# Attention stage: values ahead of the scores, turned maxima in other banks, and scores with masked keys as the stationary operand

### Which function is being tuned?

```python
def _mha(x, W_in, b_in, W_out, b_out, mask):     # x: 64 windows x 128 x 128
    q, k, v = jnp.split(x @ W_in.T + b_in, 3, axis=-1)   # then split into 16 heads of 8
    scores = jnp.einsum('bhqd,bhkd->bhqk', q, k) * scale + mask
    a = jax.nn.softmax(scores, axis=-1)
    o = jnp.einsum('bhqk,bhkd->bhqd', a, v).transpose(0, 2, 1, 3).reshape(B, T, D)
    return o @ W_out.T + b_out
```

### What was edited?

The scores took the keys as they are as the stationary operand and four masked copies of the queries, written by ScalarE, as the moving one. Now GpSimd writes four masked copies of the keys, exact (`kf`), these are stationary, and the queries move unmasked (`q32`). `values` and the output projection come ahead of the scores. The turned maxima lie in the projection's bank, the turned outputs in that of the values, the projected output `Y` in the first bank of the maxima's scores, with the waits to match.

```diff
-        qx = [st(f"qx{i}", [P, J, P]) for i in range(RING)]
+        q32 = [st(f"q32{i}", [P, P]) for i in range(RING)]
+        kf = [st(f"kf{i}", [P, J, P]) for i in range(RING)]
...
-        TR, TO, Y = psum[4][:, 0:P], psum[5][:, 0:P], psum[6][:, 3 * P:4 * P]
+        TR, TO, Y = PJ[:, 3 * P:4 * P], OB[:, 0:P], psum[4][:, 0:P]
...
-            def max_scores(u, r, g):
+            def max_scores(u, r, g, y):
                 if g == 0:
                     pe.wait_ge(q_ready, u + 1)
                     pe.wait_ge(kx_ready, u + 1)
-                    wait(pe, mxT_ready, u)
-                elif g == 1:
-                    wait(pe, onT_ready, u - 4)
-                else:
+                elif g >= 2:
                     pe.wait_ge(m_read, G * u + g - 1)
+                    if g == 2:
+                        wait(pe, y_read, y)
...
             def turn_max(u, b):
                 pe.wait_ge(m_read, G * u + G)
+                wait(pe, mxT_ready, u)
...
             def scores(u, r):
-                for g in range(G):
-                    wait(pe, exp_done, 2 * (u - 1) + 1 + g // 2)
-                    rows = slice(g * QUAD, (g + 1) * QUAD)
-                    pe.matmul(S[:, g * 512:(g + 1) * 512], kT[r][rows, :], qx[r][rows].rearrange("p j q -> p (j q)"),
-                              start=True, stop=False)
+                pe.wait_ge(kf_ready, u + 1)
+                wait(pe, exp_done, 2 * u)
+                for j in range(J):
+                    for g in range(G):
+                        rows = slice(g * QUAD, (g + 1) * QUAD)
+                        pe.matmul(S[:, g * 512 + j * P:g * 512 + (j + 1) * P], kf[r][rows, j, :], q32[r][rows, :],
+                                  start=j == 0, stop=False)
...
             def values(u, b, r):
                 wait(pe, on_ready, u)
+                wait(pe, onT_ready, u - 1)
...
-            def turn_back(u, maxima):
+            def turn_back(u):
                 pe.wait_ge(on_ready, u + 1)
                 wait(pe, onT_ready, u)
-                pe.wait_ge(m_read, G * maxima)
...
-            def out_project(w, i):
+            def out_project(w, i, maxima):
                 pe.wait_ge(onT_ready, 2 * w + 2)
+                pe.wait_ge(m_read, maxima)
...
                     maximum(0)
                     maximum(1)
+                    if there(u - 2, UNITS):
+                        values(u - 2, b, (r - 2) % RING)
+                    if b == 1 and there(w - 2):
+                        out_project(w - 2, i, G * (u + 1) + 1 if next_one else G * UNITS)
                     if here:
                         scores(u, r)
-                    if there(u - 2, UNITS):
-                        values(u - 2, b, (r - 2) % RING)
                     maximum(2)
                     maximum(3)
                     if here:
                         shift(u, b)
                         mask()
+                    if there(u - 2, UNITS):
+                        turn_sums(u - 2)
+                    if there(u - 3, UNITS):
+                        turn_back(u - 3)
                     if there(u + 3, UNITS):
                         project(u + 3, 1 - b, i if b else 1 - i)
...
                     if next_one:
-                        turn_max(u + 1, 1 - b)
-                    if there(u - 3, UNITS):
-                        turn_back(u - 3, u + 2 if next_one else UNITS)
-                    if b == 1 and there(w - 2):
                         if not there(u + 3, UNITS):
                             pe.wait_ge(v_ready, UNITS)
-                        out_project(w - 2, i)
-                    if there(u - 2, UNITS):
-                        turn_sums(u - 2)
+                        turn_max(u + 1, 1 - b)
...
-            def read_qkv(u, b, r, w):
+            def read_qkv(u, b, r):
                 act.wait_ge(qkv_done, u + 1)
                 wait(act, s_done, G * (u - 3))
-                wait(act, y_read, w)
+                wait(act, mxT_ready, u - 1)
...
-                for j in range(J):
-                    last = act.activation(qx[r][:, j, :], PJ[:, 0:P], ACT.Identity, bias=bqs[b][:, j:j + 1],
-                                          scale=cst[:, C_MQ + j:C_MQ + j + 1])
-                last.then_inc(q_ready, 1)
+                act.activation(q32[r][:], PJ[:, 0:P], ACT.Identity, bias=bqs[b][:, J:J + 1],
+                               scale=cst[:, C_SC:C_SC + 1]).then_inc(q_ready, 1)
...
+            def mask_keys_exact(u, r):
+                wait(pool, s_done, G * (u - 3))
+                pool.tensor_tensor(kf[r][:], kT[r][:].unsqueeze(1).to_broadcast([P, J, P]),
+                                   cst[:, C_MK:C_MK + J].unsqueeze(2).to_broadcast([P, J, P]), ALU.mult).then_inc(kf_ready, 1)
```

More of the change, by code:

```diff
@@ L294, in build @@
         qkv_done, k_ready, q_ready, v_ready = sem("qkv_done"), sem("k_ready"), sem("q_ready"), sem("v_ready")
-        kx_ready, m_done, m_read = sem("kx_ready"), sem("m_done"), sem("m_read")
+        kx_ready, kf_ready, m_done, m_read = sem("kx_ready"), sem("kf_ready"), sem("m_done"), sem("m_read")
         mT_done, mxT_ready = sem("mT_done"), sem("mxT_ready")
@@ L532, in maximum @@
                         if next_one:
-                            max_scores(u + 1, (r + 1) % RING, g)
+                            max_scores(u + 1, (r + 1) % RING, g, w - 1 if b else w - 2)
                     maximum(0)
                     maximum(1)
+                    if there(u - 2, UNITS):
+                        values(u - 2, b, (r - 2) % RING)
+                    if b == 1 and there(w - 2):
+                        out_project(w - 2, i, G * (u + 1) + 1 if next_one else G * UNITS)
                     if here:
                         scores(u, r)
-                    if there(u - 2, UNITS):
-                        values(u - 2, b, (r - 2) % RING)
                     maximum(2)
@@ L820, in steps @@
                     if there(u + 3, UNITS):
-                        read_qkv(u + 3, 1 - b, (r + 3) % RING, w - 2 + b)
-                        read_values(u + 3, (r + 3) % RING)
+                        read_qkv(u + 3, 1 - b, (r + 3) % RING)
                     if there(u - 1, UNITS):
                         read_sums(u - 1)
+                    if there(u + 3, UNITS):
+                        read_values(u + 3, (r + 3) % RING)
                     if i == 0 and b == 0 and c is not None:
@@ L1208, in steps @@
                         fused_stats(w - 3)
+                    if b == 1 and there(w - 2):
+                        fuse(w - 2)
                     if b == 1 and there(w - 3):
@@ L1217, in steps @@
                         reduce_max(u + 1, 1 - b, 3)
-                        read_max(u + 1, 1 - b)
                     if there(u - 3, UNITS):
                         copy_back(u - 3, (r - 3) % RING, w - 3 + b)
-                    if b == 1 and there(w - 2):
-                        fuse(w - 2)
                     if there(u - 2, UNITS):
                         normalise(u - 2)
+                    if next_one:
+                        read_max(u + 1, 1 - b)
                     if isinstance(w, int):
@@ L1414, in mask_keys @@
                 pool.wait_ge(k_ready, u + 1)
-                wait(pool, m_done, 2 * (u - 3))
+                wait(pool, m_done, G * (u - 3))
                 pool.tensor_tensor(kx[r][:], kT[r][:].unsqueeze(1).to_broadcast([P, J, P]),
@@ L1441, in linear_consts @@
                 if n in (2, 5, 7):
-                    pool.wait_ge(kx_ready, n + 3)
+                    pool.wait_ge(kf_ready, n + 3)
                 if n == 2:
@@ L1476, in steps @@
                         outer_norm(w - 3)
+                    if there(u + 2, UNITS):
+                        mask_keys_exact(u + 2, (r + 2) % RING)
                     if isinstance(w, int):
```

### Where does the old version spend its time?

How to read it: one execution, slowest core, us unless ns; L and a number is a source line. 1 busy time by engine, 2 the same in 40 slices (tenths; PEclk the granted TensorE clock), 3 DMA queues, 4 the chain that set the end, 5 groups by cost and what they waited for, 6 DMA issues and landing times.

```text
span 1490.0 us, 43046 instructions
## 1 busy us (share of the span) xinstructions
PE 1392.3 (93%) x13530; PEld 985.6 (66%) x13530; DVE 1154.2 (77%) x2839; ACT 1080.0 (72%) x2411; POOL 918.2 (62%) x1422
## 2 busy tenths in 40 slices
PE   6999999999999999999886999999997999999996
PEld 4666666666666666666553666666665888888885
DVE  5788787878887887878695999999995666676663
ACT  4888888888888888887553556655655777777774
POOL 2656565666656565656787899999982343444343
PEclk9999999999999999999997999999998999999999
DMA  3100000000000000000000000000000000000000
GB/s 97 64 15 11 14 11 14 11 11 14 11 14 11 14 11 14 11 14 4 1 0 1 1 2 0 0 0 0 0 1 2 8 7 14 14 14 7 14 14 22
DMA packets 32823, 18.02 MB, mean 12 GB/s; under 512 B 3600, under 2 KB 31376, under 8 KB 32784
## 3 DMA queue, kind: packets, MB, share of 16 engines
q1 hardware_dynamic: 31776, 17.07, 3.9%
q10 hardware_dynamic: 1008, 0.46, 0.1%
HBM read 13.33 MB, written 4.19 MB: 12 GB/s over the span
## 4 chain that ended last, share of the span: by engine, by line
PE 67%; DVE 18%; POOL 5%; issue 5%; ACT 2%; POOLq 2%; DVEq 1%; DMA 0%; ACTq 0%
PE bank L666 22%; PE bank L460 9%; PE bank L431 7%; PE bank L419 7%; DVE bank L1279 5%; DVE prod L1270 4%; PE bank L404 4%; PE bank L440 3%; PE bank L449 3%; DVE kvl L1260 2%; PE bank L424 2%; PE bank L406 2%; PE bank L405 2%; DVE mxT L1100 2%; POOL rs L1387 2%
## 5 line engine op out<-in xcount | busy, mean ns | idle before, releaser
L1094 DVE TENSOR_REDUCE m<-bank 128x4 f32<-128x512 f32 x512 | 328.6, 683 | 54.6 <-PE bank L419 46.1
L794 ACT ACTIVATE probs<-bank 128x1024 f32<-128x1024 f32 x256 | 248.2, 1022 | 43.3 <-PE bank L449 40.5
L1416 POOL TENSOR_TENSOR kx<-kT,cst 128x512 fp32r<-128x512 f32 x128 | 133.3, 1041 | 164.6 <-ACT kT L773 149.0
L776 ACT ACTIVATE qx<-bank,bqs,cst 128x128 f32<-128x128 f32 x512 | 194.2, 478 | 0.0
L1539 POOL TENSOR_TENSOR hal<-gated,hah 128x512 fp32r<-128x512 f32 x64 | 82.0, 1292 | 180.0 <-ACT hah L977 180.0
L460 PEld LDWEIGHTS bank<-probs,vz 128*32 128x32 f32 x4096 | 104.0, 109 | 96.7 <-DVE on L1109 51.2
L1503 POOL TENSOR_TENSOR kv<-va,phi 128x1152 f32<-128x1152 f32 x64 | 157.3, 2458 | 8.0 <-DVE phi L1253 8.0
L419 PE MATMUL bank<-kx,qr 32*128 32x512 f32 x512 | 138.0, 496 | 22.5 <-DVE mxT L1100 20.0
L431 PE MATMUL bank<-qx,kT 32*128 32x512 f32 x1024 | 154.8, 617 | 0.0
L986 ACT ACTIVATE hid<-bank,scol 128x512 f32<-128x512 f32 x128 | 88.4, 691 | 86.3 <-PE bank L666 86.1
L460 PE MATMUL bank<-probs,vz 128*32 128x128 f32 x4096 | 138.4, 276 | 0.7 <-DVE on L1109 0.7
(11 more groups left out here) (199 smaller groups left out, 3811.4 us busy)
## 6 DMA issues: line engine op xcount, KB each, us to landing
xTw<-in_xT SPq DMA_DIRECT2D x64, 64.0 KB, 1.8
X<-in_x SPq DMA_DIRECT2D x64, 64.0 KB, 1.8
out_y<-X SPq DMA_DIRECT2D x16, 256.0 KB, 2.3
w<-in_h1T SPq DMA_DIRECT2D x1, 1024.0 KB, 8.2
w<-in_h2T SPq DMA_DIRECT2D x1, 1024.0 KB, 10.4
cst<-in_cst SPq DMA_DIRECT2D x1, 392.0 KB, 3.7
w<-in_w3T SPq DMA_DIRECT2D x1, 256.0 KB, 2.9
w<-in_w1T SPq DMA_DIRECT2D x1, 256.0 KB, 3.2
```

The lines of the kernel that those rows point to most:

```text
L776: last = act.activation(qx[r][:, j, :], PJ[:, 0:P], ACT.Identity, bias=bqs[b][:, j:j + 1], scale=cst[:, C_MQ + j:C_MQ + j + 1])
L794: act.activation(probs[b][:, 2 * half:2 * half + 2].rearrange("p g j q -> p (g j q)"), S[:, half * 1024:(half + 1) * 1024], ACT.Exp).then_ ...
L1094: dve.tensor_reduce(m32[b][:, g, 0:J], M[:, g % 2 * 512:(g % 2 + 1) * 512].rearrange("p (j k) -> p j k", k=P), AX.X, ALU.max, negate=True) ...
L1416: pool.tensor_tensor(kx[r][:], kT[r][:].unsqueeze(1).to_broadcast([P, J, P]), cst[:, C_MK:C_MK + J].unsqueeze(2).to_broadcast([P, J, P]), ...
```

### What were the times without the change?

| | |
|---|---|
| time, median of 3 runs | 1494.08 us (1493.26 to 1495.72) |
| the profiled execution, and its span | 1491.93 us, 1490.0 us |
| busy over the span: PE, PEld, DVE, ACT, POOL | 1392.3, 985.6, 1154.2, 1080.0, 918.2 us |
| busy in 150 to 650 us (attention alone, 93 units): PE, PEld, DVE, ACT, POOL | 486.67, 332.59, 402.51, 427.87, 303.03 us |
| granted TensorE clock in 150 to 650 us | 1.00 |
| ScalarE, the four masked copies of the queries (L776), mean of one | 478 ns |
| ScalarE, the rounded queries (L774), mean of one | 461 ns |
| GpSimd, the masked keys (L1416), mean of one | 1041 ns |
| output projection, every second unit, in the chain of waits (L480, L481) | 0.37 and 0.22 us |
| projection of a unit, in the chain of waits (L404, L405, L406) | 0.42, 0.22 and 0.22 us |

### Faster or slower?

New time over old: 0.9685, so faster.

The kernel after takes 1447.1 us (median of 4 runs, 1446.45 to 1448.06), the kernel before 1493.67 us (4 runs beside it): a ratio of 0.9685, with a 95% interval from 0.9672 to 0.9699. It is faster by 47 us.

A forecast was written before the change was run, and what follows sets the result against it. The prediction took TensorE as the limit in attention (busy 486.67 of 500 us) and summed 1494 - 30 (wait removed) + 15 (weight loads) = 1479 us, with a range of 1462 to 1522 us 8 times in 10.

The forecast's parts named there:

- The wait for the copy of the turned maxima: Attention, one unit in two: TensorE's wait for VectorE's 0.44 us copy goes, gaining 0.47 us over 64 windows, 30 us.
- The step that failed: Attention units: the first's loss, about 0.47 us, was measured against the second with output projection (0.37 + 0.22 us).
- The price of 32 weight loads: TensorE's scores: 32 weight loads of 128 columns instead of 8 cost 0.12 us more per unit, 15 us lost.
- loads of different row groups overlap: TensorE's scores: eight loads in four row groups start within about 0.3 us, though one takes 184 ns, so they overlap.
- The strongest way to slower: TensorE's scores: loads stay 43 ns apart, 32 take 1.38 us, 0.5 us more; 64 us in all, about 1528 us.
- ScalarE and GpSimd: Per unit ScalarE loses three 478 ns copies and GpSimd gains a 1041 ns operation; neither sets the end, nothing counted.

### Why was the prediction too cautious?

The main cause of the measured 47 us is the new order of the work on TensorE (with the orders of VectorE and ScalarE that belong to it) together with the banks that allow it. With the old operands of the scores put back, so that order and banks are all that is left of the change, the kernel takes 1442.5 us, 52 us less than the kernel before (1495.0 us beside it). In 450 us of attention the profile books 12.2 us in which TensorE waited for the copy of the turned maxima before, and no wait for another engine after; and its turns no longer stand right behind VectorE's reduction, which took 1.55 us of projection and turns to 1.26 us. The swap of the operands, the other half of the change, costs 4.6 us there and 2.6 us when it is made alone in the kernel before.

**The wait for the copy of the turned maxima.** It was forecast that its removal brings 0.47 us in every unit without an output projection, 30 us in all. This step held: those units went from 5.33 to 4.82 us, and the copy is out of the chain of waits. But the parts of the change work only together. With the values put back behind the scores (and the projected output in the values' bank) the kernel takes 1485.9 us, because the scores then start only when ScalarE's exponent is done: from the chain, 1.03 us of the exponent's second half, then the scores, at once. With the values moved ahead alone, in the kernel before, it takes 1537.1 us, 42 us more than before, as the values then wait for VectorE's normalisation (18.9 us of 450) and the maxima still for the copy (11.4 us). The new order with the old banks, and the new orders of VectorE and ScalarE by themselves, were not run, so how much the banks bring alone is open.

**The step that failed: the sum held nothing for the turns.** The prediction took the unit with output projection as free of loss, measured the other unit's loss against it, and counted all the rest of TensorE's time as work. Yet the units with an output projection went from 5.45 to 5.26 us, and to 5.23 us with the old operands: 64 x 0.22 = 14 us for which the sum had no term, of the 22 us by which order and banks brought more than the forecast 30 us. Projection and turns took 1.55 us between mask and maxima before and take 1.26 us after, with the same matmuls. Before, the turn of the maxima stood right behind VectorE's last reduction (end 355.50 us, turn 355.56 us), so its weight load and that of the next turn started together with their matmuls; after, with two turns moved ahead of the projection, the load starts 0.11 us before its matmul, in the shadow of the projection. With the turn of the sums alone moved ahead, the turn of the maxima shrinks from 0.27 to 0.11 us in the chain and the 1.55 us to 1.33 us, which bears this out; that kernel still took 1494.5 us, the same as before, as its wait for the copy of the maxima grew from 12.2 to 21.0 us in 450 us.

**The price of 32 weight loads.** The forecast was 0.12 us a unit, 15 us in all; the runs showed 4.6 us in the new order and 2.6 us in the old, some 0.02 to 0.05 us a unit (2.6 us over 128 units, and 6.4 us by the ratios in the new order). The term was of the right sign and mis-sized, by 10 us of the 32 us by which the forecast was off. It was read in part from the values' 1.01 us against the scores' 0.86 us, and that difference comes from the place: behind the values the scores too take 1.07 us, with no load more. The reason for it, that loads of different row groups overlap, held: 32 loads start 26 ns apart, and the scores take 1.10 us with 32 loads and 1.07 us with 8 in the same place. The strongest way to slower, loads 43 ns apart and 64 us lost, did not happen.

**ScalarE and GpSimd.** Nothing was counted for either, and this was right: three copies less on ScalarE brought no net gain in the old order, where the swap alone took 2.6 us more, nor in the new, where undoing it took 4.6 us less.

In the sum: 1494 - 52 + 5 = 1447 us, where 1494 - 30 + 15 = 1479 us was forecast.

### What carries over to other kernels?

When two waits end at nearly the same time, removing one shows the other, or makes it worse: here the new place of the values alone cost 42 us, the rest of the change without it brought 9 us, and both together brought 47 us. A unit that shows no wait is not for that a unit without loss, so it is no safe measure for the loss of another. Ask of every reordering what the moved work itself waits for, and what would wait next. An engine that is busy 97% of the time can still give back more than 3%: look in the chain of waits for pieces that take longer than the same instruction elsewhere, such as a turn of 0.27 us that takes 0.11 us where its weights are loaded ahead.

### What did the hardware show that was not expected?

- 32 float32 weight loads of 32 x 128 in four row groups cost nearly nothing: they start 26 ns apart, though each takes 187 ns, and the scores take 1.10 us with them, against 1.07 us with 8 loads.
- Work in groups of 32 rows that follows work in groups of 32 columns takes about 0.2 us more than behind other work in rows, beside which it can start: the scores 1.07 against 0.86 us, the two maxima and the shift 0.66 against 0.47 us. Which of them pays it hardly changes the sum of these pieces.
- A turn that starts right behind the VectorE reduction it waits for costs about 0.16 us more (0.27 against 0.11 us in the chain, its record 328 against 273 ns), with no idle time booked ahead of its matmul.
